# The rows of c and of the maximum as four 32-row matmuls, once per round and ahead of the other products

## The chip, the cores and the metric

The kernel runs on one core of a Trainium2 chip. The metric is the device time of one execution in microseconds (us); lower is better. A profiled execution gives the trace that is read here: TensorE (PE, with its weight loads as PEld), VectorE (DVE), ScalarE (ACT), GpSimd (POOL) and the queue SP, which issues most transfers.

## What is computed

Four layers of attention with a feed-forward block, over 2 sequences of 1024 tokens of width 128, with 16 heads of 64; then a gate from a mixture of 8 experts. The part that matters:

```python
AC = jnp.einsum('bqhd,bkhd->bhqk', q + u, k)
BD = jnp.einsum('bqhd,khd->bhqk', q + v, kr)
prob = jax.nn.softmax((AC + BD) * inv_sqrt_d, axis=-1)
vec = jnp.einsum('bhqk,bkhd->bqhd', prob, val).reshape(b, s_len, H * DH)
h = layer_norm(h + vec @ W_o[i], ln1_g[i], ln1_b[i])
```

The kernel writes AC + BD as (q + u)(k + kr) + c, where c = (v - u) kr depends on the head and the key alone, and takes from it a bound on the maximum of each query's row.

## The kernel before

After the experts there are 8 stages (2 sequences by 4 layers). In a stage the 16 heads go in 8 pairs; a pair holds one head on partitions 0 to 63 and the other on 64 to 127. All products of a pair that need more than single precision of the reduced kind are made in three parts, high by high, low by high and high by low (`k_hi`, `k_lo`, `q_hi`, `q_lo`).

A pair has 16 steps: 2 halves of 512 queries by 8 tiles of 128 keys. Two steps make a round, so a pair has 8 rounds (`d` from 0 to 7), with the first half's queries in rounds 0 to 3. `scores` (L484) makes, for each step, four passes; a pass is two 64-row matmuls side by side, one per head, each into its own bank of the four banks of `sc`: `k_hi q_hi`, `k_lo q_hi`, `k_hi q_lo`, and the rows, `k_row q_row`. On each head's 64 partitions `k_row` has the two parts of c (high and low) and a row of ones, `q_row` two rows of ones and the negated bound of the query's maximum, and zeros below, so this fourth pass adds c and subtracts the maximum. ACT then takes the exponential of a step's two banks at once (L724), and one round later `weighted_values` (L498) multiplies the probabilities with the values into `pv`. DVE and POOL add the probabilities up (L952, L1046, L1053).

The bound on the maximum is made for later queries at the same time: `max_pair` (L467) makes two 64-row matmuls into the two banks of `mxp`, from every fourth query, and DVE reduces them with c (`junk<-mxp,c_all`, L935). There is one `mxp`, so a maximum pair waits until DVE has reduced the pair before it. The table `MAX_AT` puts two maximum pairs into a round: rounds 0 to 2 end the second half of the pair at hand, rounds 3 to 7 belong to the next pair. After eight of them DVE writes `m_hi` (L941), and SP copies the half's row for each head into `q_row` (`max_rows`, L297). The last pair of a stage has no next pair, so its rounds 3 to 7 have no maxima.

After the weighted values, a round has a projection for the next pair or the sums of the exponentials (`BANK_AT`): rounds 0 and 1 project the halves of k (six passes each), 2 and 4 those of q (three passes), rounds 3 and 5 have sums (L505), 6 and 7 nothing. ACT rounds each projection to its high part (L702, L704) and DVE takes the low part from it (L924, L926); on DVE this stands ahead of the next round's reductions. Every engine works in the order of its code, with waits on counted semaphores; nothing is scheduled by a planner. The order on PE within a round is:

```python
if m:
    max_pair(*m[0])
scores(n, 2 * d)
scores(n, 2 * d + 1)
if m:
    max_pair(*m[1])
```

and behind it the weighted values and the projection or the sums. Before the pairs of a stage PE makes the values (with ten maximum pairs of the first pair between), and behind them the output projection and the feed-forward block.

Of the kernel before, what the change touches and what calls it, by code (L numbers as in the profile page):

```python
# [9 lines left out]
HALF = 512  # L10
# [16 lines left out]
def build(nc, a, out_t):  # L27
# [9 lines left out]
    with ctx:  # L37
# [6 lines left out]
        def need(eng, s, count):  # L44
            if count > 0:
                eng.wait_ge(s, count)

        def raw(x):
            return x.bitcast(f32)
# [27 lines left out]
        k_hi = sb("k_hi", [128, 2, SEQ], f32r)  # L77
# [132 lines left out]
        def _(sp):  # L210
# [72 lines left out]
            def load_k_rows(m, l, p):  # L283
                need(sp, st_done, 16 * (m - 1))
                for h in range(2):
                    sp.dma_start(raw(k_row[64 * h:64 * h + 2, m % 2, :]), c_dram[l, 2 * p + h, 1:3, :])\
                        .then_inc(k_row_in[m % 2], 16)
# [6 lines left out]
            def max_rows(m, half):  # L294
                sp.wait_ge(m_done, 2 * m + half + 1)
                for h in range(2):
                    sp.dma_start(raw(q_row[64 * h + 2:64 * h + 3, m % 2, half * HALF:(half + 1) * HALF]),  # L297
                                 raw(m_hi[:, half, h, :])).then_inc(m_row[half], 16)

# [7 lines left out]
            for g in range(STAGES):  # L307
# [5 lines left out]
                if g == 0:  # L313
                    sp.wait_ge(row_ready, 5)
                load_k_rows(n0, l, 0)
# [55 lines left out]
        def _(pe):  # L371
# [85 lines left out]
            def max_pair(m, t):  # L457
# [10 lines left out]
                last.then_inc(mx_mm, 1)  # L468

            def scores(n, step):  # L470
                half, kt, s, r = step // 8, step % 8, n % 2, 2 * (step % 2)
                if step == 0:
                    pe.wait_ge(lo_done, 4 * n + 3)
                    pe.wait_ge(k_row_in[s], 32 * (n // 2 + 1))
                if step == 8:
                    pe.wait_ge(lo_done, 4 * n + 4)
                if kt == 0:
                    pe.wait_ge(m_row[half], 32 * (n + 1))
                need(pe, exp_done, 16 * n + step - 1)
                ks, qs = slice(kt * 128, (kt + 1) * 128), slice(half * HALF, (half + 1) * HALF)  # L480
                for j, (key, query) in enumerate(((k_hi, q_hi), (k_lo, q_hi), (k_hi, q_lo), (k_row, q_row))):
                    for h in range(2):
                        hs = slice(64 * h, 64 * h + 64)
                        last = nc.tensor.matmul(sc[:, r + h, :], key[hs, s, ks], query[hs, s, qs], start=(j == 0), stop=(j == 3))  # L484
                last.then_inc(st_done, 1)
# [46 lines left out]
            for g in range(STAGES):  # L532
# [27 lines left out]
                for p in range(PAIRS):  # L560
                    n = n0 + p
                    for d in range(8):
                        m = [(n + ahead, t) for ahead, t in MAX_AT[d] if p + ahead < PAIRS]
                        if m:
                            max_pair(*m[0])
# [232 lines left out]
        def _(dve):  # L798
# [130 lines left out]
            def max_reduce(m, t):  # L929
# [8 lines left out]
                if t % 8 == 7:  # L938
                    dve.wait_ge(mx_red, 2 * (16 * m + t + 1))
                    need(dve, m_row[half], 32 * m)  # L940
                    nc.vector.tensor_tensor(m_hi[:, half, :, :], mx[:, half, :, :, 0], mx[:, half, :, :, 1],  # L941
                                            ALU.min).then_inc(m_done, 1)
# [66 lines left out]
        def _(pool):  # L1009
# [50 lines left out]
            pool.wait_ge(row_zero, 2)  # L1060
            for h in range(2):
                nc.gpsimd.memset(raw(k_row[64 * h:64 * h + 3, :, :]), 1.0).then_inc(row_ready, 1)
                nc.gpsimd.memset(raw(q_row[64 * h:64 * h + 2, :, :]), 1.0).then_inc(row_ready, 1)
            pool.wait_ge(row_ready, 4)
            pool.sem_inc(row_ready, 1)
# [78 lines left out]
```

## Time and profile before

| | |
|---|---|
| median of 3 runs | 3950.23 us (3942.34 to 3950.97) |
| profiled execution, its own time | 3948.22 us |
| its span | 3946.4 us |
| PE busy | 3557.5 us |
| DVE busy | 2354.2 us |
| POOL busy | 1886.0 us |
| ACT busy | 1658.8 us |
| mean granted clock of PE | 0.959 of full speed |

A line of a timeline has the start in us, the time it took, the engine, the line of the code, the operation, what it writes and reads with the shape, how many instructions were merged, and in brackets the idle time ahead of it with what ended that. Matmuls that lie side by side show as x2 with one start, and the time of a matmul includes its way through the array, so the distance between two starts tells the pace, and not the time that one took.

### The profile page before, as it was taken

What the parts mean: (1) busy time and instruction counts of PE and PEld (TensorE: products, weight loads), DVE (VectorE), ACT (ScalarE), POOL (GpSimd) and SP (SyncE); (2) the same over time, 40 slices, a digit from 0 to 9 for tenths busy, and PEclk for the clock granted to TensorE, in tenths of its full rate; (3) what the DMA queues carried; (4) which work ended last, traced back from release to release, by engine and by line L of the source; (5) the groups of instructions that cost most, each with busy time, mean ns of one, the idle gap of its engine ahead of it and who ended that gap; (6) DMA issues with size and microseconds to landing.
All of it is one profiled execution on the core that took longest, in us unless ns stands there. A gap on an engine that the chain in (4) does not pass through costs nothing.

```text
span 3946.4 us, 52231 instructions
## 1 busy us (share of the span) xinstructions
PE 3557.5 (90%) x18144; PEld 1957.7 (50%) x18144; DVE 2354.2 (60%) x6082; ACT 1658.8 (42%) x2151; POOL 1886.0 (48%) x1479
## 2 busy tenths in 40 slices
PE   5988999799988999789996999889997999979998
PEld 4764554455534555355543555345553555445553
DVE  6875665466645666456654666556664566546664
ACT  4763443344433444244433444334442444334442
POOL 2234655156533566155541565335661555526652
PEclk8999999899998999999998999989998999989999
DMA  3231110211102110211103111021102111021110
GB/s 117 65 119 43 48 41 5 96 37 38 35 26 93 37 38 19 80 49 44 36 3 118 38 37 36 25 93 38 38 19 83 42 47 36 5 95 37 40 34 19
DMA packets 191231, 192.23 MB, mean 49 GB/s; under 512 B 49036, under 2 KB 158736, under 8 KB 189936
## 3 DMA queue, kind: packets, MB, share of 16 engines
q1 hardware_dynamic: 181464, 154.29, 13.2%
q10 hardware_dynamic: 9504, 34.61, 2.2%
q8 instruction: 144, 2.36, 0.2%
q14 instruction: 119, 0.97, 0.1%
HBM read 148.67 MB, written 38.60 MB: 47 GB/s over the span
## 4 chain that ended last, share of the span: by engine, by line
PE 66%; DVE 14%; ACT 6%; issue 3%; POOL 2%; DMA 1%; SPq 0%; ACTq 0%; POOLq 0%; DVEq 0%
PE pv L498 20%; PE sc L484 15%; PE mxp L467 10%; DVE junk L935 8%; PE pj L454 8%; PE pj L505 3%; ACT probs L724 2%; ACT q_hi L704 2%; PE sc L614 2%; PE pv L599 2%; POOL acc L1053 2%; PE pj L599 2%; DVE acc L952 1%; DVE q_lo L926 1%; PE sc L587 1%
## 5 line engine op out<-in xcount | busy, mean ns | idle before, releaser
L935 DVE CUSTOM_DVE_ANT_0 junk<-mxp,c_all 128x512 f32<-128x512 f32 x2048 | 1329.9, 687 | 664.4 <-PE mxp L467 661.9
L1053 POOL TENSOR_TENSOR acc<-acc,probs 128x512 f32<-128x512 f32 x1024 | 1322.7, 1297 | 818.9 <-DVE acc L952 459.3
L724 ACT ACTIVATE probs<-sc 128x1024 f32<-128x1024 f32 x1024 | 998.6, 1024 | 841.6 <-PE sc L484 826.3
L498 PE MATMUL pv<-probs,v_slot 128*64 128x512 f32 x4096 | 990.0, 605 | 0.0
L467 PE MATMUL mxp<-k_hi,q_hi 64*128 64x512 f32 x2048 | 579.2, 558 | 145.6 <-DVE mx L935 89.6
L467 PEld LDWEIGHTS mxp<-k_hi,q_hi 64*128 64x128 f32 x2048 | 321.1, 306 | 555.3 <-DVE mx L935 249.0
L1046 POOL TENSOR_TENSOR acc<-probs 128x512 f32<-128x512 f32 x256 | 323.6, 1286 | 551.2 <-ACT probs L724 551.2
L952 DVE TENSOR_TENSOR acc<-acc,probs 128x512 f32<-128x512 f32 x512 | 404.7, 790 | 130.1 <-ACT probs L724 105.0
L498 PEld LDWEIGHTS pv<-probs,v_slot 128*64 128x64 f32 x4096 | 249.1, 136 | 424.9 <-issue 350.6
L484 PE MATMUL sc<-q_hi,k_hi 64*128 64x512 f32 x2048 | 416.3, 399 | 43.2 <-DMA q_row<-m_hi 43.2
L484 PE MATMUL sc<-q_row,k_row 64*128 64x512 f32 x2048 | 412.4, 393 | 0.0
L484 PE MATMUL sc<-q_hi,k_lo 64*128 64x512 f32 x2048 | 411.7, 394 | 0.0
L484 PE MATMUL sc<-q_lo,k_hi 64*128 64x512 f32 x2048 | 410.2, 391 | 0.0
L484 PEld LDWEIGHTS sc<-q_hi,k_hi 64*128 64x128 f32 x2048 | 208.0, 196 | 98.6 <-issue 61.7
L924 DVE TENSOR_TENSOR k_lo<-pj,k_hi 128x512 fp32r<-128x512 f32 x120 | 83.0, 692 | 276.2 <-ACT k_hi L702 276.2
L484 PEld LDWEIGHTS sc<-q_lo,k_hi 64*128 64x128 f32 x2048 | 199.7, 187 | 40.6
L484 PEld LDWEIGHTS sc<-q_row,k_row 64*128 64x128 f32 x2048 | 199.7, 186 | 40.1
L484 PEld LDWEIGHTS sc<-q_hi,k_lo 64*128 64x128 f32 x2048 | 198.4, 187 | 38.8
L714 ACT ACTIVATE srow<-pj 128x512 f32<-128x512 f32 x128 | 76.7, 599 | 280.2 <-PE pj L505 280.2
L702 ACT ACTIVATE k_hi<-pj 128x512 fp32r<-128x512 f32 x120 | 71.7, 597 | 265.9 <-PE pj L454 265.9
L926 DVE SCALAR_TENSOR_TENSOR q_lo<-pj,u_cols,q_hi 128x512 fp32r<-128x512 f32 x112 | 84.1, 751 | 166.1 <-ACT q_hi L704 166.1
L1034 POOL TENSOR_TENSOR w_hi<-w_raw,zeros 128x384 fp32r<-128x384 f32 x64 | 64.3, 1005 | 224.1 <-DMA w_raw<-in_W_r 171.6
(198 smaller groups left out, 3571.6 us busy)
## 6 DMA issues: line engine op xcount, KB each, us to landing
c_all<-c_scratch SPq DMA_DIRECT2D x128, 512.0 KB, 4.9
v_scratch<-big ACTq DMA_DIRECT2D x64, 512.0 KB, 2.6
v_slot<-v_scratch SPq DMA_DIRECT2D x64, 512.0 KB, 4.1
big<-route_scratch SPq DMA_DIRECT2D x8, 1024.0 KB, 7.2
w_raw<-in_W_qkv SPq DMA_DIRECT2D x64, 128.0 KB, 2.2
w_raw<-in_W_r SPq DMA_DIRECT2D x64, 64.0 KB, 2.1
big<-in_W_qkv SPq DMA_DIRECT2D x8, 512.0 KB, 3.9
w_o<-in_W_o SPq DMA_DIRECT2D x8, 512.0 KB, 6.5
```

The source lines that it names most:

```text
L454: last = nc.tensor.matmul(dst, wt[:, k, :], x[:, cols], start=(j == 0), stop=(j == len(ops) - 1))
L467: last = nc.tensor.matmul(mxp[:, h, :], queries, k_hi[hs, s, c * HALF:(c + 1) * HALF], start=True, stop=True)
L484: last = nc.tensor.matmul(sc[:, r + h, :], key[hs, s, ks], query[hs, s, qs], start=(j == 0), stop=(j == 3))
L498: last = nc.tensor.matmul(pv[64 * h:64 * h + 64, :], v_slot[:, s, kt, 64 * h:64 * h + 64], probs[:, step % 4, h, :], start=(kt == 0), stop ...
L505: last = nc.tensor.matmul(pj[64 * h:64 * h + 64, :], ones[:, :], acc[:, half, h, :], start=True, stop=True)
L599: last = nc.tensor.matmul(acc_bank[o % 2], w_o[:, o // 2, :], vecT[:, o // 2, (o % 2) * HALF:(o % 2 + 1) * HALF], start=(o < 2), stop=(o > ...
L724: nc.scalar.activation(probs[:, step % 4, :, :], sc[:, r:r + 2, :], ACT.Exp, scale=SCALE).then_inc(exp_done, 1)
L926: nc.vector.scalar_tensor_tensor(q_lo[:, m % 2, cs], src, u_cols[:, p:p + 1], raw(q_hi[:, m % 2, cs]), op0=ALU.add, op1=ALU.subtract).then ...
L935: nc.vector.tensor_tensor_reduce(junk[:, h, :], mxp[:, h, :], c_all[:, s, h, c * HALF:(c + 1) * HALF], -1.0, 3.0e38, ALU.add, ALU.min, mx[ ...
L952: nc.vector.tensor_tensor(acc[:, half, 0, :], acc[:, half, 0, :], probs[:, step % 4, 0, :], ALU.add).then_inc(add_done[half][0], 1)
L1046: nc.gpsimd.tensor_tensor(acc[:, half, h, :], probs[:, 2 * d % 4, h, :], probs[:, (2 * d + 1) % 4, h, :], ALU.add).then_inc(add_done[half] ...
L1053: nc.gpsimd.tensor_tensor(acc[:, half, h, :], acc[:, half, h, :], probs[:, step % 4, h, :], ALU.add).then_inc(add_done[half][h], 1)
```

## The change

The fourth pass leaves `scores`. A new function, `row_scores`, makes the rows of both steps of a round at once: `k_row` and `q_row` now hold the same three rows four times, at partitions 0, 32, 64 and 96, and four 32-row matmuls, one for each head and step, go each into its own bank of `sc`. This function stands first in the round, ahead of the first maximum pair, and opens the accumulation that `scores` closes. With it the waits for the rows of c and of the maximum, and for the exponentials, move to the start of the round; the exponentials of both steps of the round before must be done, where each step waited for its own banks. SP loads the key rows and the maximum's rows four times instead of two, and POOL sets ones at the start at four places.

```diff
             def load_k_rows(m, l, p):
                 need(sp, st_done, 16 * (m - 1))
-                for h in range(2):
-                    sp.dma_start(raw(k_row[64 * h:64 * h + 2, m % 2, :]), c_dram[l, 2 * p + h, 1:3, :])\
+                for r in range(4):
+                    sp.dma_start(raw(k_row[32 * r:32 * r + 2, m % 2, :]), c_dram[l, 2 * p + r // 2, 1:3, :])\
                         .then_inc(k_row_in[m % 2], 16)
...
                 sp.wait_ge(m_done, 2 * m + half + 1)
-                for h in range(2):
-                    sp.dma_start(raw(q_row[64 * h + 2:64 * h + 3, m % 2, half * HALF:(half + 1) * HALF]),
-                                 raw(m_hi[:, half, h, :])).then_inc(m_row[half], 16)
+                for r in range(4):
+                    sp.dma_start(raw(q_row[32 * r + 2:32 * r + 3, m % 2, half * HALF:(half + 1) * HALF]),
+                                 raw(m_hi[:, half, r // 2, :])).then_inc(m_row[half], 16)
...
+            def row_scores(n, d):
+                half, s = d // 4, n % 2
+                if d == 0:
+                    pe.wait_ge(k_row_in[s], 64 * (n // 2 + 1))
+                if d % 4 == 0:
+                    pe.wait_ge(m_row[half], 64 * (n + 1))
+                need(pe, exp_done, 16 * n + 2 * d)
+                for r in range(4):
+                    rs, kt = slice(32 * r, 32 * r + 32), 2 * (d % 4) + r % 2
+                    nc.tensor.matmul(sc[:, 2 * (r % 2) + r // 2, :], k_row[rs, s, kt * 128:(kt + 1) * 128],
+                                     q_row[rs, s, half * HALF:(half + 1) * HALF], start=True, stop=False)
+
             def scores(n, step):
...
-                    pe.wait_ge(k_row_in[s], 32 * (n // 2 + 1))
...
-                if kt == 0:
-                    pe.wait_ge(m_row[half], 32 * (n + 1))
-                need(pe, exp_done, 16 * n + step - 1)
...
-                for j, (key, query) in enumerate(((k_hi, q_hi), (k_lo, q_hi), (k_hi, q_lo), (k_row, q_row))):
+                for j, (key, query) in enumerate(((k_hi, q_hi), (k_lo, q_hi), (k_hi, q_lo))):
...
-                        last = nc.tensor.matmul(sc[:, r + h, :], key[hs, s, ks], query[hs, s, qs], start=(j == 0), stop=(j == 3))
+                        last = nc.tensor.matmul(sc[:, r + h, :], key[hs, s, ks], query[hs, s, qs], start=False, stop=(j == 2))
...
                         m = [(n + ahead, t) for ahead, t in MAX_AT[d] if p + ahead < PAIRS]
+                        row_scores(n, d)
                         if m:
                             max_pair(*m[0])
```

On PE, a round before, from the end of a projection to the weighted values:

```order
L454 MATMUL pj<-h_hi,w_lo 128x512
L467 MATMUL mxp<-k_hi,q_hi 128x512 x2
L484 MATMUL sc<-q_hi,k_hi 128x512 x2
L484 MATMUL sc<-q_hi,k_lo 128x512 x2
L484 MATMUL sc<-q_lo,k_hi 128x512 x2
L484 MATMUL sc<-q_row,k_row 128x512 x2
L484 MATMUL sc<-q_hi,k_hi 128x512 x2
L484 MATMUL sc<-q_hi,k_lo 128x512 x2
L484 MATMUL sc<-q_lo,k_hi 128x512 x2
L484 MATMUL sc<-q_row,k_row 128x512 x2
L467 MATMUL mxp<-k_hi,q_hi 128x512 x2
L498 MATMUL pv<-probs,v_slot 64x512 x4
```

The same round on PE now (L479 is `row_scores`, L492 `scores`):

```order
L454 MATMUL pj<-h_hi,w_lo 128x512
L479 MATMUL sc<-q_row,k_row 128x512 x4
L467 MATMUL mxp<-k_hi,q_hi 128x512 x2
L492 MATMUL sc<-q_hi,k_hi 128x512 x2
L492 MATMUL sc<-q_hi,k_lo 128x512 x2
L492 MATMUL sc<-q_lo,k_hi 128x512 x2
L492 MATMUL sc<-q_hi,k_hi 128x512 x2
L492 MATMUL sc<-q_hi,k_lo 128x512 x2
L492 MATMUL sc<-q_lo,k_hi 128x512 x2
L467 MATMUL mxp<-k_hi,q_hi 128x512 x2
L506 MATMUL pv<-probs,v_slot 64x512 x4
```

Two row passes left the stretch between the two maximum pairs, where six score passes remain, and the four row matmuls stand together ahead of the first maximum pair.

On SP, where the rows of the maximum for the next pair are issued, before:

```order
L275 DMA w_raw<-in_W_r 128x128
L297 DMA q_row<-m_hi 1x128x4 x2
L280 DMA c_all<-c_scratch 128x1024 x2
L286 DMA k_row<-c_scratch 2x1024 x2
L291 DMA v_slot<-v_scratch 128x8x128
```

And now:

```order
L275 DMA w_raw<-in_W_r 128x128
L297 DMA q_row<-m_hi 1x128x4 x4
L280 DMA c_all<-c_scratch 128x1024 x2
L286 DMA k_row<-c_scratch 2x1024 x4
L291 DMA v_slot<-v_scratch 128x8x128
```

The order on SP is the same; the maximum's rows and the key rows are four transfers each instead of two.

## Rows read from the trace of the kernel before

**Rows 1.** The page, part 1: busy us (share of the span) xinstructions.
```profile
PE 3557.5 (90%) x18144; PEld 1957.7 (50%) x18144; DVE 2354.2 (60%) x6082; ACT 1658.8 (42%) x2151; POOL 1886.0 (48%) x1479
```
**Rows 2.** The list of waits: engine line waited for, us, times, longest us.
```profile
PE mxp L467 <- DVE mx L935: 89.6, 240, 1.5
...
PE mxp L467 <- ACT q_hi L704: 43.5, 56, 0.8
...
PE sc L484 <- DMA q_row<-m_hi: 43.2, 8, 6.2
```
**Rows 3.** PE in order of time, first pair of the first stage and its end.
```profile
307.50 0.80 PE L484 MATMUL sc<-q_hi,k_hi 64*128 64x512 f32 x2 [5.84 <-DMA q_row<-m_hi]
...
320.20 0.62 PE L467 MATMUL mxp<-k_hi,q_hi 64*128 64x512 f32 x2
...
322.90 0.63 PE L467 MATMUL mxp<-k_hi,q_hi 64*128 64x512 f32 x2 [0.23 <-DVE mx L935]
...
327.07 0.62 PE L467 MATMUL mxp<-k_hi,q_hi 64*128 64x512 f32 x2 [0.78 <-ACT q_hi L704]
...
329.37 0.47 PE L467 MATMUL mxp<-k_hi,q_hi 64*128 64x512 f32 x2
...
343.16 0.62 PE L467 MATMUL mxp<-k_hi,q_hi 64*128 64x512 f32 x2
343.62 0.40 PE L484 MATMUL sc<-q_hi,k_hi 64*128 64x512 f32 x2
...
345.45 0.41 PE L467 MATMUL mxp<-k_hi,q_hi 64*128 64x512 f32 x2
...
347.90 0.62 PE L467 MATMUL mxp<-k_hi,q_hi 64*128 64x512 f32 x2 [0.18 <-DVE mx L935]
...
350.16 0.44 PE L467 MATMUL mxp<-k_hi,q_hi 64*128 64x512 f32 x2
...
352.39 0.63 PE L467 MATMUL mxp<-k_hi,q_hi 64*128 64x512 f32 x2
```
**Rows 4.** DVE in order of time, the same pair.
```profile
322.15 0.69 DVE L935 CUSTOM_DVE_ANT_0 junk<-mxp,c_all 128x512 f32<-128x512 f32 x1
...
328.46 0.69 DVE L935 CUSTOM_DVE_ANT_0 junk<-mxp,c_all 128x512 f32<-128x512 f32 x1
...
343.82 0.69 DVE L935 CUSTOM_DVE_ANT_0 junk<-mxp,c_all 128x512 f32<-128x512 f32 x1 [1.97 <-PE mxp L467]
...
344.44 0.69 DVE L935 CUSTOM_DVE_ANT_0 junk<-mxp,c_all 128x512 f32<-128x512 f32 x1
```
**Rows 5.** PE in order of time, rounds without maxima, last pair of the first stage.
```profile
646.39 0.49 PE L484 MATMUL sc<-q_hi,k_hi 64*128 64x512 f32 x2
646.73 0.39 PE L484 MATMUL sc<-q_hi,k_lo 64*128 64x512 f32 x2
646.96 0.40 PE L484 MATMUL sc<-q_lo,k_hi 64*128 64x512 f32 x2
...
650.30 0.50 PE L484 MATMUL sc<-q_hi,k_hi 64*128 64x512 f32 x2
```
**Rows 6.** PE in order of time, output projection: a 32-row product between 128-row ones.
```profile
669.72 0.49 PE L587 MATMUL sc<-rrow,sel 32*128 32x512 f32 x1
670.14 1.12 PE L599 MATMUL pj<-big,w_o 128*128 128x512 f32 x2
```
**Rows 7.** The page, part 5: the exponentials' group, busy us, mean ns | idle before.
```profile
L724 ACT ACTIVATE probs<-sc 128x1024 f32<-128x1024 f32 x1024 | 998.6, 1024 | 841.6 <-PE sc L484 826.3
```
**Rows 8.** SP in order of time, the maximum's rows in the first two pairs.
```profile
302.73 1.23 SPq L297 DMA_DIRECT2D q_row<-m_hi  x2
...
348.01 1.12 SPq L297 DMA_DIRECT2D q_row<-m_hi  x2
```
**Rows 9.** These transfers (tile m_hi) from 380 to 640 us, and from 1290 to 1640.
```profile
DMA to landing us min/median/max: 1.9/1.9/2.0
...
DMA to landing us min/median/max: 1.9/2.2/3.1
```

More of the change, by code:

```diff
@@ L313, in _ @@
                 if g == 0:
-                    sp.wait_ge(row_ready, 5)
+                    sp.wait_ge(row_ready, 9)
                 load_k_rows(n0, l, 0)
@@ L939, in max_reduce @@
                     dve.wait_ge(mx_red, 2 * (16 * m + t + 1))
-                    need(dve, m_row[half], 32 * m)
+                    need(dve, m_row[half], 64 * m)
                     nc.vector.tensor_tensor(m_hi[:, half, :, :], mx[:, half, :, :, 0], mx[:, half, :, :, 1],
@@ L1060, in _ @@
             pool.wait_ge(row_zero, 2)
[L1061 to L1064, printed above, removed]
+            for r in range(4):
+                nc.gpsimd.memset(raw(k_row[32 * r:32 * r + 3, :, :]), 1.0).then_inc(row_ready, 1)
+                nc.gpsimd.memset(raw(q_row[32 * r:32 * r + 2, :, :]), 1.0).then_inc(row_ready, 1)
+            pool.wait_ge(row_ready, 8)
             pool.sem_inc(row_ready, 1)
```

## The prediction

> **What bounds the kernel now.** I read the page's busy times first, then the list of waits, then the order of time on PE, DVE and SP in the first stage, and took one round apart. PE is busy for nine tenths of the span [rows 1], so products taken from PE should shorten it. But the waits [rows 2] say that PE is held by others at fixed places: 240 times a maximum pair waits for DVE's reduction of the pair before it, 56 times for ACT's q_hi, and 8 times, once a stage, the scores wait for the rows of the maximum. 56 is the number of pairs that have a next pair to prepare (7 in each of 8 stages), and 240 is a little over 4 times that: the same four places in every such pair. I number the rounds of a pair 0 to 7 and call the two maximum pairs of a round m0 and m1; there is one buffer for both (mxp), so m1 cannot start before m0 is reduced.
>
> **One round, taken apart** (us). Round 6 [rows 3]: m0 at 343.16, first score pass at 343.62, so 0.46; eight passes of 0.23 (the spacing of [rows 5], 646.73 to 646.96); m1 at 345.45, which is 2.29 after m0. DVE [rows 4]: m0's first reduction starts at 343.82 (0.66 after m0) and its second ends at 344.44 + 0.69 = 345.13. So m1 came 0.32 after the reduction. Where it does wait, it comes 0.06 after it (322.15 + 0.69 = 322.84, m1 at 322.90). The soonest m1 can follow m0 is therefore 0.66 + 1.31 + 0.06 = 2.03, and PE's own way with six passes is 0.46 + 6 x 0.23 = 1.84. This is the point on which the forecast turns: of two passes taken from between m0 and m1 (0.46), only 2.29 - 2.03 = 0.26 come back; the rest becomes a wait for DVE.
>
> **What the change adds per round: the row block.** As many matmuls as before, four, but as one pass of four side by side in place of two passes of two, and ahead of m0. Two costs are not in the trace as such. First, the pass of four: two side by side take 0.23, and a pass of two twice would be 0.46; I take 0.23: the two of a pass share it already, each on rows and a bank of its own, and the four do the same. Second, the change of shape from 32 rows to the 64 rows of m0. The nearest row is a lone 32-row product between 128-row ones [rows 6]: 669.72 to 670.14, 0.42, that is 0.23 and 0.19 for weights that could not be loaded ahead and for the way out. A first pass of scores behind another shape shows the way in by itself: 646.39 to 646.73, 0.34 instead of 0.23. So the block costs 0.42, between 0.23 (no cost of shape) and 0.65 (0.42 and a second pass of two). m0's own way in, 0.46 instead of 0.23, is paid now and stays.
>
> The Trainium skill ("TensorE: Matmul & The Clock Gate", Part 3, measured speedup) gives four 32-row tiles of 512 columns 3.07 times the speed of one, so that four take 4/3.07 = 1.3 of one. By that page the pass would be 0.30 and the block 0.49, and the sum below would rise by 232 x 0.07 = 16 us; the sum goes by the rows.
>
> **Round by round, in the pairs 2 to 7 of a stage (48 pairs).**
> - Rounds 0 and 4: m0 follows at once. +0.42 - 0.26 = +0.16 each, 0.32 a pair, 15.4 us. The first pair of a stage has it in round 4: 8 x 0.16 = 1.3.
> - Rounds 1, 2, 5: m1 is late today. The chain is projection, ACT's k_hi or q_hi, DVE's low half, then m0's reduction (round 2: m0 at 320.20, m1 at 322.90 with 0.23 of wait). The block fits: 0.42 + 1.84 = 2.26 is under 2.70, and m0's reduction, whose first half starts at 322.15 - 0.62 = 321.53, needs m0 by 320.87, against 320.62. No change. If the block took 0.65, m0 would come at 320.85, which just fits, and m1 by PE's way at 322.69.
> - Round 3: PE waits 0.78 for q_hi ahead of m0 (327.07); the block lies inside this. m1 was at 329.37, m0's reduction ends at 328.46 + 0.69, so m1 moves to 329.21: -0.16, in 56 pairs -9.0.
> - Rounds 6 and 7 hang together: round 7's m0 waits for DVE (347.90, 0.18 of wait), whose work of round 6 (m0, two additions, m1) starts 0.42 later. So m0 of round 7 comes at 348.32; by PE's own way the block would start at 347.72 + 0.16 = 347.88 and end at 348.30, in time. Then 2.03 to m1, 350.35 instead of 350.16: +0.19, in 56 pairs 10.6.
>
> **The last pair of a stage.** Three rounds with maxima and no projection: +0.16 each. Five without: 0.42 - 0.46 = -0.04 each (the way in to the scores stays). 8 x (0.48 - 0.20) = 2.2. The new wait, that the block needs both exponentials of the round before, I cost at nothing. It is covered by the weighted values and their change of shape: from 646.39 the second exponential of the round ends about 0.34 + 0.46 + 0.2 + 2.05 = 3.1 later (an estimate: two at ACT's 1.02 [rows 7], and 0.2 between engines), and the next round starts after 3.9. Without this cover, 0.5 in each of the 40 rounds would be 20 us.
>
> **SP.** Two more transfers per half of maximum rows, four instead of two on the key rows. Two take SP 1.12 to 1.23 [rows 8]. Queued behind them on SP are the c and v loads of the next pair, which have most of a pair's time. At the stage's start nothing covers them: the scores start when the rows land (307.50, 5.84 of wait [rows 3]), so two more issues cost 1.2; and m0, which now runs within that wait, comes behind the block, at a lower granted clock: 0.42 + 0.46 - 0.46 at full clock, some 0.6 here. 8 x 1.8 = 14.4 (bounds 3, the block alone, and 20, issue and clock both worse). In later pairs: issue at 348.01, second one 0.56 later, landing 1.9 after it [rows 9], 350.5, against a round start at 352.39: 1.9 spare. Two more issues and the DVE's delay (0.42, less the 0.19 by which the round itself moves) leave 0.5. In the third stage landing takes up to 3.1 [rows 9], and there, and in the stage with the same layer, 14 pairs may wait 0.3 to 0.6: 5 us (bounds 0 and 20).
>
> **Sum.** 15.4 + 1.3 - 9.0 + 10.6 + 2.2 + 14.4 + 5 = +40 us on the profiled execution's 3948.2, so 3988 (the runs' median, 3950.2, would give 3990).
>
> **Rivals.**
> (a) The change of shape costs nothing and m0's weights load beside the block. PE does load the next pass's weights ahead within one shape. In this trace every change of shape shows the opposite, from 128 to 32 rows and back too [rows 6]. Then the block is 0.34, m0 loses 0.23, and m1 follows 1.80 after it. Rounds 0 and 4: 0.34 + 1.80 - 2.29 = -0.15; rounds 6 and 7: +0.11 - 0.46 = -0.35; round 3 as above, since its weights are q_hi itself; last pair -0.15 x 3 and -0.23 x 5. That is -14.4 - 1.2 - 19.6 - 9.0 - 12.8 + 14 = -43, 3905. It decides for faster from the point where block and m0's load have together lost 0.21 in the 232 rounds of (b), (40 + 8)/232. The Trainium skill ("TensorE: Matmul & The Clock Gate", Part 3, the mechanism) has the queue pull a weight load ahead when the row groups differ or the load goes to the background buffer; that is this rival, and no row here shows it across shapes. Chance 0.13.
> (b) The four do not run side by side, but two and two. Nothing in the trace has four. The block is 0.65 and is bare in 3 rounds of 48 pairs, 3 of 8 first pairs and 8 of 8 last pairs, 232 rounds: +53, 4041. Chance 0.08.
> (c) The change does nothing that can be seen: the block at 0.33 (-0.09 x 232 = -21), the stage's start at 3 instead of 14.4, no late rows: 40 - 21 - 11 - 5 = +3, 3951. Chance 0.11.
>
> **How the numbers follow.** Forecast 3988, chance 0.68, between 3965 (the block at 0.33) and 4010 (the pass of four at 0.30). 8 in 10: 3940 to 4042, which takes in (b) and (c) and leaves (a) out. A measurement of this kernel tells about 0.2%, 8 us, from no change. Faster by that: 0.13, from (a), and 0.02 of (c); within it 0.09 of (c); slower: the forecast and (b), 0.76.
>
> **What would show it.** Right, if m0 starts 0.42 after the block, the list of waits has m1 behind DVE's reduction in all rounds with maxima (some 480 instead of 240 waits: 8 in each of 56 pairs, 3 in each of 8), the wait for q_hi ahead of m0 falls under 0.4, and the wait for the maximum's rows is near 7 us per stage. Wrong, if m0 starts 0.23 behind the block with no load bare, if the block's four weight loads stand one behind the other, or if waits for exponentials stand ahead of the block. If m1's waits stay at four places a pair, the sum has lost its main term.

## The result and the profile after

The changed kernel takes 4077.76 us (median of 6 runs, 4051.85 to 4132.26), the kernel before 3947.45 (6 runs, 3942.34 to 3950.97). The ratio is 1.0326 [1.0291, 1.0361], so the change costs 130 us; 40 were forecast. The profiled execution is the longest of the runs, 4132.26, with a span of 4130.5; what sets it apart is the granted clock, told below.

The page of the changed kernel, part 1 (busy us, share of the span, instructions), and the list of waits (engine, line, what is waited for, us, times, longest), as in [rows 1] and [rows 2]:

```profile
PE 3742.1 (91%) x18144; PEld 1870.5 (45%) x18144; DVE 2325.5 (56%) x6082; ACT 1654.5 (40%) x2151; POOL 1891.9 (46%) x1483
```

```profile
PEld mxp L467 <- DVE mx L944: 323.5, 536, 1.1
...
PE mxp L467 <- DVE mx L944: 77.9, 219, 0.6
...
PE sc L479 <- DMA q_row<-m_hi: 67.8, 9, 8.9
...
PE mxp L467 <- ACT q_hi L713: 19.3, 56, 0.3
```

The same list of the kernel before has, for PE's weight loads:

```profile
PEld mxp L467 <- DVE mx L935: 249.0, 318, 1.5
```

PE got longer, not shorter: 3742 us busy instead of 3557 for the same number of matmuls. Its own waits for DVE fell a little. What grew is the waits of its *weight loads* for DVE, from 318 to 536. That is the row on which the result turns.

PE in the order of time, rounds 2 and 3 and then 6 and 7 of the first pair, as in [rows 3] (start, time, engine, line, what it writes and reads, and in brackets the idle time ahead):

```profile
327.91 0.51 PE L479 MATMUL sc<-q_row,k_row 32*128 32x512 f32 x4
328.35 0.63 PE L467 MATMUL mxp<-k_hi,q_hi 64*128 64x512 f32 x2
...
330.61 0.63 PE L467 MATMUL mxp<-k_hi,q_hi 64*128 64x512 f32 x2 [0.25 <-DVE mx L944]
...
333.93 0.50 PE L479 MATMUL sc<-q_row,k_row 32*128 32x512 f32 x4
334.77 0.62 PE L467 MATMUL mxp<-k_hi,q_hi 64*128 64x512 f32 x2 [0.34 <-ACT q_hi L713]
...
351.24 0.51 PE L479 MATMUL sc<-q_row,k_row 32*128 32x512 f32 x4
351.67 0.62 PE L467 MATMUL mxp<-k_hi,q_hi 64*128 64x512 f32 x2
352.13 0.40 PE L492 MATMUL sc<-q_hi,k_hi 64*128 64x512 f32 x2
...
353.70 0.62 PE L467 MATMUL mxp<-k_hi,q_hi 64*128 64x512 f32 x2
354.25 1.94 PE L506 MATMUL pv<-probs,v_slot 128*64 128x512 f32 x8
356.12 0.50 PE L479 MATMUL sc<-q_row,k_row 32*128 32x512 f32 x4
356.55 0.62 PE L467 MATMUL mxp<-k_hi,q_hi 64*128 64x512 f32 x2
...
358.59 0.62 PE L467 MATMUL mxp<-k_hi,q_hi 64*128 64x512 f32 x2
359.14 1.94 PE L506 MATMUL pv<-probs,v_slot 128*64 128x512 f32 x8
361.01 0.50 PE L479 MATMUL sc<-q_row,k_row 32*128 32x512 f32 x4
```

The row block takes 0.43 (351.24 to 351.67; 0.44 at 327.91), and m1 follows m0 by 2.03 (351.67 to 353.70), both as forecast. But then the weighted values come 0.55 after m1 (353.70 to 354.25). In the kernel before they came 0.33 after it in the rounds whose m1 did not wait, and 0.55 in those whose m1 did:

```profile
322.90 0.63 PE L467 MATMUL mxp<-k_hi,q_hi 64*128 64x512 f32 x2 [0.23 <-DVE mx L935]
323.46 1.94 PE L498 MATMUL pv<-probs,v_slot 128*64 128x512 f32 x8
...
345.45 0.41 PE L467 MATMUL mxp<-k_hi,q_hi 64*128 64x512 f32 x2
345.78 1.94 PE L498 MATMUL pv<-probs,v_slot 128*64 128x512 f32 x8
```

The weight loads of m1 say why. First the kernel before, round 6, then the changed one, the same round (PEld in the order of time):

```profile
344.99 0.19 PEld L484 LDWEIGHTS sc<-q_row,k_row 64*128 64x128 f32 x2
345.22 0.32 PEld L467 LDWEIGHTS mxp<-k_hi,q_hi 64*128 64x128 f32 x2
```

```profile
353.05 0.20 PEld L492 LDWEIGHTS sc<-q_lo,k_hi 64*128 64x128 f32 x2
353.70 0.31 PEld L467 LDWEIGHTS mxp<-k_hi,q_hi 64*128 64x128 f32 x2 [0.45 <-DVE mx L944]
```

Before, m1's weights went in at 345.22, beside the last score pass, 0.23 ahead of m1's start at 345.45. Now they go in at 353.70, at m1's own start: the wait for DVE stands ahead of the load too, so the load has nothing beside it (a bare load, from here on). m1's row reads 0.62 instead of 0.41, and everything behind it is 0.22 later. The Trainium skill ("TensorE: Matmul & The Clock Gate", Part 2) says that PE's queue pulls weight loads ahead of matmuls in flight. The trace agrees for an m1 that is free to go (345.22), and shows the load of an m1 that waits at m1's own start (353.70).

By round, from one m0 to the next in a middle pair of a stage (us):

| round | 0 | 1 | 2 | 3 | 4 | 5 | 6 | 7 | pair |
|---|---|---|---|---|---|---|---|---|---|
| before | 6.10 | 6.71 | 6.86 | 5.42 | 5.39 | 6.13 | 4.74 | 4.50 | 45.85 |
| after | 6.48 | 6.72 | 6.43 | 5.86 | 5.77 | 6.13 | 4.88 | 4.89 | 47.16 |

That is 1.31 us a pair. For whole stages I take three marks on PE: from the last selection product of one output projection to the first weighted values (the start of a stage, its first wait for the maximum's rows within), from there to the first selection product of the next output projection (the pairs), and from there to its last one (the projection). Summed over the 8 stages:

| us | start | pairs | projection |
|---|---|---|---|
| before | 947.7 | 2805.0 | 149.6 |
| after | 982.8 | 2882.3 | 222.6 |
| difference | +35.1 | +77.3 | +73.0 |

The three sum to 185 us; the two spans differ by 184. Part of the first column is paid once, in the first stage: POOL now sets ones at four places instead of two, four more fills of 1.8 us each, and behind them it splits the weights (x_split) that PE needs for the values. PE in the changed kernel, and then in the kernel before:

```profile
277.53 0.80 PE L561 MATMUL sc<-x_split,h_hi 128*128 128x512 f32 x1 [8.89 <-POOL x_split L1086]
```

```profile
274.92 0.51 PE L553 MATMUL sc<-x_split,h_hi 128*128 128x512 f32 x1 [1.43 <-POOL x_split L1077]
```

PE's wait there grew by 7.5 us, which had no term in the forecast. Nor had the third column. The first stage's end in the changed kernel shows what it holds: PE in the order of time, and then stretches of time (length, busy us and count of PE, PEld, DVE, ACT, POOL, the granted clock, DMA share, GB/s), which answers to [rows 6]:

```profile
683.49 1.07 PE L513 MATMUL pj<-acc,ones 128*64 128x512 f32 x2 [1.00 <-POOL acc L1062]
684.50 1.20 PE L596 MATMUL sc<-rrow,sel 32*128 32x512 f32 x4
685.87 2.05 PE L608 MATMUL pv<-big,w_o 128*128 128x512 f32 x2 [0.17 <-DVE big L1001]
687.85 0.79 PE L596 MATMUL sc<-rrow,sel 32*128 32x512 f32 x1
688.57 2.08 PE L608 MATMUL pj<-big,w_o 128*128 128x512 f32 x2
```

```profile
600.00:680.00 80.00, 78.50 (x444) 37.08 (x444) 44.72 (x111) 37.08 (x43) 49.61 (x38) 1.00 0.05 10
...
685.90:723.20 37.30, 37.30 (x42) 11.43 (x43) 11.38 (x18) 0.00 (x0) 1.99 (x2) 0.50 0.02 6
...
1657.00:1681.00 24.00, 23.31 (x50) 8.03 (x50) 12.64 (x20) 0.60 (x1) 2.45 (x3) 1.00 0.04 10
```

The kernel before, the same place in its first stage:

```profile
668.70:690.00 21.30, 21.30 (x44) 7.14 (x44) 11.99 (x19) 0.00 (x0) 1.99 (x2) 1.00 0.04 11
```

From 685.9 on PE's granted clock is 0.50, that is 1.2 GHz in place of 2.4, after 80 us at 1.00 in which PE was busy for 78.5. A selection product and its output product take 2.7 instead of 1.48, and the projection lasts 33.3 instead of 18.7. This (a fall, from here on) happens in 5 of the 8 stages of the profiled execution and in none of the kernel before; the stretch at 1657, the end of the third stage, stayed at 1.00. The runs of the changed kernel spread by 80 us, those of the kernel before by 9, and the mean clock goes with the time (4051.85 at 0.960, 4074.15 at 0.952, 4132.26 at 0.938).

### The profile page after: what moved, and what is told of

It reads as the page before. It is cut to its first block, busy times and chain, and to the rows that moved or that the text cites. A ratio compares the mean times of both kernels' runs of the same rounds, so it can differ in the third digit from the quotient of the medians.

```text
span 4130.5 us, 52555 instructions
## 1 busy us (share of the span) xinstructions
PE 3742.1 (91%) x18144; PEld 1870.5 (45%) x18144; DVE 2325.5 (56%) x6082; ACT 1654.5 (40%) x2151; POOL 1891.9 (46%) x1483
## 4 chain that ended last, share of the span: by engine, by line
PE 68%; DVE 15%; ACT 5%; issue 2%; POOL 2%; DMA 1%; SPq 0%; POOLq 0%; DVEq 0%; ACTq 0%
PE pv L506 22%; PE mxp L467 12%; PE sc L492 10%; DVE junk L944 8%; PE pj L454 7%; PE sc L479 3%; PE pj L513 3%; PE pv L608 2%; PE pj L608 2%; DVE q_lo L935 2%; ACT q_hi L713 2%; PE sc L623 2%; ACT k_hi L711 2%; POOL acc L1062 2%; DVE k_lo L933 1%
## 5 line engine op out<-in xcount | busy, mean ns | idle before, releaser
L467 PE MATMUL mxp<-k_hi,q_hi 64*128 64x512 f32 x2048 | 642.9, 624 | 108.9 <-DVE mx L944 77.9
L961 DVE TENSOR_TENSOR acc<-acc,probs 128x512 f32<-128x512 f32 x512 | 375.2, 733 | 132.4 <-ACT probs L733 107.0
L492 PE MATMUL sc<-q_hi,k_hi 64*128 64x512 f32 x2048 | 411.0, 396 | 0.0
L492 PE MATMUL sc<-q_lo,k_hi 64*128 64x512 f32 x2048 | 410.5, 395 | 0.0
L492 PE MATMUL sc<-q_hi,k_lo 64*128 64x512 f32 x2048 | 410.3, 395 | 0.0
L479 PE MATMUL sc<-q_row,k_row 32*128 32x512 f32 x2048 | 261.2, 499 | 68.8 <-DMA q_row<-m_hi 67.8
L479 PEld LDWEIGHTS sc<-q_row,k_row 32*128 32x128 f32 x2048 | 99.2, 183 | 381.2 <-issue 361.4
L492 PEld LDWEIGHTS sc<-q_hi,k_hi 64*128 64x128 f32 x2048 | 205.8, 196 | 31.5 <-issue 9.8
L492 PEld LDWEIGHTS sc<-q_lo,k_hi 64*128 64x128 f32 x2048 | 196.8, 186 | 42.1
L492 PEld LDWEIGHTS sc<-q_hi,k_lo 64*128 64x128 f32 x2048 | 195.9, 186 | 43.5
L1001 DVE TENSOR_TENSOR big<-sc,big 128x512 f32<-128x512 f32 x128 | 86.0, 690 | 164.3 <-PE sc L596 139.1
```

The costliest lines, as they stand in the source:

```text
L467: last = nc.tensor.matmul(mxp[:, h, :], queries, k_hi[hs, s, c * HALF:(c + 1) * HALF], start=True, stop=True)
L479: nc.tensor.matmul(sc[:, 2 * (r % 2) + r // 2, :], k_row[rs, s, kt * 128:(kt + 1) * 128], q_row[rs, s, half * HALF:(half + 1) * HALF], sta ...
L961: nc.vector.tensor_tensor(acc[:, half, 0, :], acc[:, half, 0, :], probs[:, step % 4, 0, :], ALU.add).then_inc(add_done[half][0], 1)
```

## The experiments

### The rows left out

Does PE have anything to gain from fewer passes, and is a waiting m1 dear without any new shape? The kernel before, with the row pass taken away:

```diff
-                for j, (key, query) in enumerate(((k_hi, q_hi), (k_lo, q_hi), (k_hi, q_lo), (k_row, q_row))):
+                for j, (key, query) in enumerate(((k_hi, q_hi), (k_lo, q_hi), (k_hi, q_lo))):
...
-                        last = nc.tensor.matmul(sc[:, r + h, :], key[hs, s, ks], query[hs, s, qs], start=(j == 0), stop=(j == 3))
+                        last = nc.tensor.matmul(sc[:, r + h, :], key[hs, s, ks], query[hs, s, qs], start=(j == 0), stop=(j == 2))
```

> The kernel before, with the pass of the rows left out of the scores altogether (so c and the maximum are missing from them; the exponential's scale is divided by 64 to keep its results finite). Two passes of 0.23 fewer in each of 512 rounds and nothing in their place. Theory: in the rounds where m1 follows m0 without a projection between, DVE's reduction then ends last; m1 follows m0 by 2.03 instead of 2.29, and since it waits, its own weights load bare, so that it takes 0.55 instead of 0.33 to the weighted values. A round 0 or 4 gains 0.04, rounds 1, 2 and 5 nothing; only the last pair's rounds without maxima gain 0.46 each. In all 20 to 30 us, 3917 to 3927. Rival, that PE's own work sets the time and the row block is what costs in the changed kernel: 512 x 0.46 = 236 us less, some 3710. If the first holds, no placing of the rows can win more than these 30 us.

Measured: 3926.42 (8 runs), 0.9947 [0.9932, 0.9962], by the ratio 21 us less than before. PE lost 1024 passes, and 1024 x 0.23 would be 236 us. In the trace (PE, round 6 of the first pair):

```profile
345.62 0.62 PE L467 MATMUL mxp<-k_hi,q_hi 64*128 64x512 f32 x2
...
347.65 0.62 PE L467 MATMUL mxp<-k_hi,q_hi 64*128 64x512 f32 x2
348.21 1.94 PE L498 MATMUL pv<-probs,v_slot 128*64 128x512 f32 x8
```

2.03 from m0 to m1, and 0.56 from m1 to the weighted values, with no 32-row matmul anywhere in the round. So both numbers belong to the wait for DVE and not to the new shape: of the 0.46 taken from between m0 and m1 only 0.26 is gained, and the bare load takes 0.22 of that. A middle pair is 45.70 instead of 45.85. With DVE as it is, this is about the most that the change could have gained if its block were free.

### The block behind m0

If m0 goes first, its reduction runs beside the block, and m1 should not wait. The changed kernel with two lines exchanged:

```diff
-                        row_scores(n, d)
                         if m:
                             max_pair(*m[0])
+                        row_scores(n, d)
```

> The changed kernel with the row block behind the first maximum pair instead of ahead of it; nothing else differs. Theory (m1's wait for DVE and its bare weights are what costs): the block then lies between m0 and m1, m1 follows m0 by about 2.47 (way out 0.09, block 0.43, way in 0.10) against 2.03 that DVE needs, does not wait, and comes 0.33 ahead of the weighted values. Rounds 0, 3, 4 and 7 cost 0.17 each against the kernel before instead of 0.4, a pair 46.5 instead of 47.2 (45.85 before). About 3947 + 56 x 0.67 + 15 for the stage's starts = 4000, and more where the clock falls at a stage's end. Rival (the block costs by itself, wherever it is): a pair stays at 47.2, 4045 to 4080.

Measured: 4035.2 (4 runs, 4021.38 to 4062.67), 1.0223 [1.018, 1.0267]. PE, round 6 of the first pair:

```profile
350.61 0.62 PE L467 MATMUL mxp<-k_hi,q_hi 64*128 64x512 f32 x2
351.16 0.50 PE L479 MATMUL sc<-q_row,k_row 32*128 32x512 f32 x4
351.60 0.50 PE L492 MATMUL sc<-q_hi,k_hi 64*128 64x512 f32 x2
...
353.10 0.39 PE L467 MATMUL mxp<-k_hi,q_hi 64*128 64x512 f32 x2
353.42 1.94 PE L506 MATMUL pv<-probs,v_slot 128*64 128x512 f32 x8
```

m1 is at 0.39 and the weighted values follow it by 0.32: the load is covered again. A middle pair is 46.55, 0.61 less than with the block ahead, though m1 now follows m0 by 2.49. It is still 0.70 over the kernel before, because the block stands between two changes of shape: m0 to block is 0.55, block to scores 0.44, and the scores' way in 0.34. The pairs' sum is 2845.1, 40 over before, and one stage of the profiled execution fell to the half clock.

### SP's transfers alone

The kernel before, with the four copies of the key rows and of the maximum's rows that the change needs; the added copies meet zeros in the 64-row passes (shown is the edit for the maximum's rows, that for the key rows is of the same kind):

```diff
-                for h in range(2):
-                    sp.dma_start(raw(q_row[64 * h + 2:64 * h + 3, m % 2, half * HALF:(half + 1) * HALF]),
-                                 raw(m_hi[:, half, h, :])).then_inc(m_row[half], 16)
+                for r in range(4):
+                    sp.dma_start(raw(q_row[32 * r + 2:32 * r + 3, m % 2, half * HALF:(half + 1) * HALF]),
+                                 raw(m_hi[:, half, r // 2, :])).then_inc(m_row[half], 16)
```

> The kernel before with the changed kernel's transfers alone: key rows and the maximum's rows go to four places, while the products stay as before (the two further copies meet zeros in the other operand). Theory: only the starts of the stages are late, the wait for the maximum's rows there grows from 5.4 to 7 or 8 us; 8 times 2 to 3, so 3963 to 3972, rounds unchanged (a pair 45.85). Rival, that transfers, by being late within the stages too, make up most of the 130 us: over 4000, with waits for the rows in many pairs.

Measured: 3960.47 (10 runs, 3952.27 to 3975.13), 1.0036 [1.0021, 1.0052], 10 us more by the medians and 14 by the ratio. By the three marks the starts are 957.1 (+9.4) and the pairs 2807.2 (+2.2). So the two more transfers at a stage's start cost some 1.2, which is what their issue takes on SP (2.52 for four against 1.23 for two in [rows 8]), and the later pairs lose nearly nothing. The 9.4 are rough: the starts of two kernels further down, with POOL's addition and with the other scale, come to 953.7 and 949.8, though nothing that stands at the starts differs from the kernel before but the scale of the second.

### Half of DVE's reduction

If the lost time is DVE's reduction coming last, a shorter reduction should make the change free or better. Both kernels with the reduction over 256 of the 512 columns (so the maximum is taken from half of the keys' columns), and with the extra product of the next experiment so that the clock stays up:

```diff
-                    nc.vector.tensor_tensor_reduce(junk[:, h, :], mxp[:, h, :], c_all[:, s, h, c * HALF:(c + 1) * HALF],
+                    nc.vector.tensor_tensor_reduce(junk[:, h, 0:256], mxp[:, h, 0:256], c_all[:, s, h, c * HALF:c * HALF + 256],
```

> The kernel before with each maximum reduction over 256 of its 512 columns (so the bound on the maximum is taken from half of the keys; the exponential's scale is divided by 64 to keep its results finite), and with one more product in the wait for POOL at each stage's end, as in the run named filler. This is the measure for the next run. DVE's chain between m0 and m1 is shorter by some 0.5, so the waits for DVE in rounds 1, 2 and 5 go, and m1 comes 2.30 after m0 everywhere: a pair falls from 45.85 to about 44, 3840 to 3870.

> The changed kernel with the same two edits: reductions over 256 of 512 columns (the exponential's scale divided by 64), and the product in the wait at each stage's end. Theory: what made the change slower in the rounds is DVE's reduction of m0, which ends last when two passes less lie ahead of m1. With half the reduction m1 follows m0 by 1.84 without a wait and comes 0.33 ahead of the weighted values, so the row block costs 0.43 and saves 0.46, and it hides in the wait for q_hi in round 3. Then a pair takes 0.03 x 7 + 0.4 = 0.6 less than in half_reduce_before: the changed kernel is the faster one, by 10 to 30 us after the later starts of the stages. Rival, that the block's change of shape is what costs: half_reduce stays 50 us or more slower than half_reduce_before.

Measured: 3796.12 (0.9618 [0.9604, 0.9632]) for the kernel before with this edit, lower than the 3840 expected since the starts gain as well (947.7 to 905.1), and 3794.67 (0.9616 [0.9601, 0.963]) for the changed one. A reduction is now 0.42 instead of 0.69. PE in the changed kernel with it:

```profile
349.39 0.51 PE L479 MATMUL sc<-q_row,k_row 32*128 32x512 f32 x4
349.82 0.62 PE L467 MATMUL mxp<-k_hi,q_hi 64*128 64x512 f32 x2
...
351.67 0.40 PE L467 MATMUL mxp<-k_hi,q_hi 64*128 64x512 f32 x2
352.00 1.94 PE L506 MATMUL pv<-probs,v_slot 128*64 128x512 f32 x8
```

The block still takes 0.43, but m1 follows m0 by 1.85, which is PE's own way, and its load is covered (0.33). With DVE out of the way the change takes 21.3 us *off* the pairs (2697.4 to 2676.1) where it put 77 on. The total shows nothing of it, because the starts of the stages give it back: 905.1 to 926.6, +21.5. So the change is not bad by itself. In the kernel as it is, DVE takes its gain and asks for a bare load on top, and at the starts it pays some 20 us here (and 17 in the next experiment), POOL's fills among them.

### The clock: the wait for POOL filled

PE's last wait ahead of the fall is the 1.00 for POOL's last sum (0.81 in the kernel before). The changed kernel with one more product, whose result nobody reads, between the last sums of the two heads:

```diff
-            def sums(n, half):
+            def sums(n, half, fill=False):
                 for h in range(2):
+                    if fill and h == 1:
+                        nc.tensor.matmul(mxp[0:64, 0, :], v_slot[:, n % 2, 7, 0:64], probs[:, 3, 0, :], start=True, stop=True)
```

> The changed kernel with one more product (the last one of the weighted values made again, its result not used) in the wait at the end of each stage, where the sums stand 1.0 us for POOL. Theory: the granted clock falls in the output projection of some stages (in 5 of 8 of the profiled execution, 17.6 us each) because PE stands idle just ahead of it; with the wait filled the clock stays, and the kernel takes 4040 to 4055, less than without the added work. Rival, that the clock falls because four 32-row products in one pass leave PE with less to do over all rounds: the clock falls in some stages as now, 4070 to 4130.

Measured: 4046.57 (4 runs, 4041.97 to 4050.3), 1.0243 [1.0227, 1.0258]. The spread of the runs is down to 8 us, and no stage of the profiled execution has a fall: the projections sum to 149.6, the pairs to 2882.5, and the starts to 964.9. This is the change without the clock: +77.5 and +17.2, together 95 of the 96 us by which it is slower. The five starts behind a fall are also longer, by 14.9 together, so one fall costs about (73.0 + 14.9)/5 = 17.6 us, and the 31 us between the two medians are between one and two falls a run. The longest run fits: 4132.26 less five falls is 4044.3, inside the range of the runs with the filled wait.

The same product with m0 ahead of the block:

> The changed kernel with the row block behind the first maximum pair and with the product in the wait at each stage's end: the two edits that helped by themselves. Theory: they add up, since they act at different places. m0_first without a fall of the clock is 4026 - 17.6 = 4008 by its profiled execution, which had one; so 4003 to 4015, all runs close together, and still slower than before, since a pair takes 46.55 against 45.85 (39 us) and the starts of the stages are later. Rival, that m0_first's spread has another cause: 4025 to 4040.

Measured: 4002.22 (4 runs, 4001.06 to 4014.85), 1.0147 [1.0129, 1.0166]. The two edits add up, with the pairs at 2844.4, and the kernel before stays ahead.

### The clock: a longer wait without the block

Is the longer idle time enough? The kernel before with one more addition on POOL ahead of its last sum of each stage:

```diff
+                nc.gpsimd.tensor_tensor(pad[:, :], zeros[:, 0:128], zeros[:, 0:128], ALU.add)
                 row_sums(n0 + 7, 7)
```

> The kernel before with one small addition more on POOL (128 x 128, into a tile that nothing reads) ahead of its last two additions of each stage, so that PE's wait for POOL at the stage's end grows from 0.8 to some 1.1. Theory: this idle time, of 1.0 in the changed kernel, is what lets the granted clock fall in the output projection; then some of the 8 stages lose 17.6 us here too, 3965 to 4050, with runs that differ by such steps. Rival, that the fall comes from the four 32-row products: the kernel loses only the delay, 8 x 0.3, and stays within 3945 to 3960.

Measured: 3955.63 (10 runs, 3949.32 to 3958.87), 1.0016 [1.0007, 1.0026]. PE waits longer than in the changed kernel and its clock stays up in all 8 stages:

```profile
PE pj L506 <- POOL acc L1054: 9.2, 8, 1.2
```

9.2/8 = 1.15 a stage. The kernel without rows waited 1.4 there and kept its clock too. So a wait of this length is not enough by itself.

### The clock: the block in some pairs only

The changed kernel with the 64-row passes of before in the last pair of each stage, and the reverse, the kernel with the block in the last pair alone; both with POOL's addition. In these two, the pairs with 64-row passes add c and subtract the maximum twice.

```diff
+                old = n % PAIRS == PAIRS - 1
...
-                for j, (key, query) in enumerate(((k_hi, q_hi), (k_lo, q_hi), (k_hi, q_lo))):
+                ops = [(k_hi, q_hi), (k_lo, q_hi), (k_hi, q_lo)] + [(k_row, q_row)] * old
+                for j, (key, query) in enumerate(ops):
...
-                        row_scores(n, d)
+                        if p + 1 < PAIRS:
+                            row_scores(n, d)
```

> The changed kernel, with the last pair of each stage in the order of before: 64-row passes for the rows, within the scores (on four copies of the rows this counts c and the maximum twice in that pair; the exponential's scale is divided by 64). POOL has the small addition of pool_delay at each stage's end, so that PE's wait there is at least as long as in the changed kernel. Waits of 1.15 and 1.4 for POOL brought no fall of the clock in pool_delay and no_rows, so idle time alone is not its cause. Theory: the four 32-row products of the last pair's rounds, ahead of the wait, are the other half; then the clock does not fall in the output projection here, and the kernel takes 4040 to 4055. Rival, that the seven pairs ahead or the timing are enough: falls as in the changed kernel, 4060 to 4130 with steps of 17.6.

> The reverse: the order of before in all pairs but the last of each stage, and the row block of the changed kernel in the last pair alone, with the same addition on POOL (c and the maximum count twice in the seven other pairs; scale divided by 64). Theory: the block in the last pair and the wait for POOL together let the clock fall in some of the stages: some 3970 (10 for the transfers, 3 for POOL, 5 for the last pair's rounds) and one to five times 17.6, 3985 to 4060, with runs that differ by such steps. Rival, that the last pair has nothing to do with it: 3965 to 3975, runs close together.

Measured: 4113.11 (4073.07 to 4122.89), 1.0408 [1.0356, 1.0461], without blocks in the last pair, and 4018.96 (4005.72 to 4055.79), 1.0178 [1.0149, 1.0206], with blocks in it alone. Both fall: in 2 and in 5 of the 8 stages of the profiled executions, and by their times the other runs of the first (4110 to 4123, the profiled one 4073) probably fell more often. PE in the first, at the end of its first stage, and the waits for POOL of the second:

```profile
682.52 1.07 PE L522 MATMUL pj<-acc,ones 128*64 128x512 f32 x2 [1.15 <-POOL acc L1072]
...
684.89 1.73 PE L618 MATMUL pv<-big,w_o 128*128 128x512 f32 x2 [0.17 <-DVE big L1011]
...
687.27 2.08 PE L618 MATMUL pj<-big,w_o 128*128 128x512 f32 x2
```

```profile
PE pj L522 <- POOL acc L1072: 10.9, 8, 1.4
```

So the theory that it takes blocks just ahead of the wait is out: with a last pair of the old form the clock fell too, though the last block lay a whole pair back.

These two kernels use another scale in the exponential (a 64th). The kernel before with the addition and that scale, as a control:

```diff
-                nc.scalar.activation(probs[:, step % 4, :, :], sc[:, r:r + 2, :], ACT.Exp, scale=SCALE).then_inc(exp_done, 1)
+                nc.scalar.activation(probs[:, step % 4, :, :], sc[:, r:r + 2, :], ACT.Exp, scale=SCALE / 64).then_inc(exp_done, 1)
```

> The control for the two runs before: the kernel before with the small addition on POOL (pool_delay) and with the exponential's scale divided by 64, as in last_pair_old and last_pair_new, but with no 32-row block anywhere. Both of those had falls of the clock in the output projection (2 and 5 of 8 stages in their profiled executions), whichever pairs had the blocks. Theory: the blocks, in whichever pair of the stage, are the other half of the cause beside the wait; then there is no fall here, 3950 to 3960, runs close together. Rival, that the changed data of the probabilities let the clock fall: falls here too, 3970 to 4050, and the two runs before say nothing of the blocks.

Measured: 3952.52 (6 runs, 3946.97 to 3958.89), 1.0022 [1.0006, 1.0039], no fall. So the scale by itself does not bring one. Together, one profiled execution each; the last two columns have the time, in us, from the clock's rise to 1.00 early in a stage's first pair to the end of PE's wait for POOL, in the stages that kept the clock and in those that fell:

| kernel | blocks in | PE's wait for POOL, a stage | stages at half clock | kept the clock at | fell at |
|---|---|---|---|---|---|
| before | no pair | 0.81 (1.01 in one stage) | 0 of 8 | 353.7 to 355.1 | |
| before, POOL's addition | no pair | 1.15 | 0 of 8 | 353.7 to 355.5 | |
| before, addition and scale | no pair | 1.16 | 0 of 8 | 353.7 to 355.4 | |
| before, rows left out | no pair | 1.4 | 0 of 8 | 350.1 to 352.2 | |
| changed | all pairs | 1.0 | 5 of 8 | 364.2 to 365.0 | 362.9 to 363.1 |
| changed, block behind m0 | all pairs | 1.0 | 1 of 8 | 358.1 to 359.1 | 359.7 |
| changed, last pair old | seven pairs | 1.15 | 2 of 8 | 363.4 to 364.2 | 362.5, 362.9 |
| changed, block in the last pair alone | last pair | 1.4 | 5 of 8 | 354.3 to 355.6 | 355.9 to 356.7 |
| changed, wait filled | all pairs | 0.15 | 0 of 8 | 362.9 to 364.6 | |

The rise that this is counted from, as stretches of time in the first stage of the changed kernel (0.50, then 1.00, from 320.57 on; the end of the wait at 683.49 is 362.9 behind it):

```profile
318.00:320.55 2.55, 2.55 (x10) 1.61 (x7) 1.31 (x4) 1.36 (x2) 0.88 (x1) 0.50 0.04 6
320.60:323.00 2.40, 2.40 (x17) 1.54 (x17) 1.07 (x2) 0.61 (x2) 1.59 (x2) 1.00 0.00 0
```

Shown is that the fall needs the open wait: with it filled, two stages kept their clock at 362.9 and 363.0, where the changed kernel lost it in all five between 362.9 and 363.1. That it needs the blocks is not shown. All 13 falls come 1.7 to 2.7 us behind the end of the wait, and within each kernel the stages that fell and those that did not, with the same blocks and waits of nearly the same length, differ in the time of the last two columns. No stage without blocks had its wait at such a time: theirs end at 355.5 or sooner, and every fall has 355.9 or more. So the blocks may act on the clock, or they may only make the stage longer, so that the wait comes at another time. Which of the two it is stays open, as no run keeps this time and leaves the blocks out.

## Why the prediction was right and where it was wrong

The sign and the main mechanism held, the size did not: 4077.76 lies above the range that ended at 4042. The 130 us are 77 in the pairs (forecast: 15.4 + 1.3 - 9.0 + 10.6 + 2.2, which is 20.5, and 5 for late rows), 17 at the starts (forecast 14.4; 7.5 of the 17 are POOL's fills, no term), and between 31 and 36 at the half clock (no term): 31 by the kernel with the filled wait, 36 as what is left.

- **The block at 0.42** held, with 0.43 to 0.44. The Trainium skill ("TensorEngine Tiling (Array Packing)", Key Properties) says that a change of tiling mode drains TensorE; the block agrees, as it takes 0.2 more than the 0.23 of a pass among its like. The four do lie side by side, so rivals (a), no cost of the shape, and (b), two and two, are both out, as is the pass of four at 0.30, with a block of 0.49, and (c), nothing to be seen, is out by the result.
- **m1 no sooner than 2.03 after m0** held to the hundredth, in the changed kernel and in the one without rows.
- **The term that failed: "only 2.29 - 2.03 = 0.26 come back; the rest becomes a wait for DVE"**, with +0.42 - 0.26 = +0.16 for rounds 0 and 4. The step counts what a waiting m1 loses up to its start, and not what it loses behind it. An m1 that waits has its weights loaded only then, and the weighted values come 0.55 after it instead of 0.33. So rounds 0 and 4 cost 0.38 each (0.16 + 0.22, as the table of rounds shows), and rounds 6 and 7 together 0.53 instead of 0.19: two loads less 0.10, since round 7's m0 no longer waits for DVE. Round 3's gain of 0.16 is eaten too (rounds 2 and 3 together +0.01). That is 1.31 a pair instead of 0.35. The trace of before had it: its rounds 1, 2 and 5, whose m1 waited, show 0.55 (322.90 to 323.46), and its round 6 shows 0.33 (345.45 to 345.78). The prediction took the second price of the same change, m0's 0.46 instead of 0.23, from that trace, but asked for this price of a load that isn't covered only where the shape changes, not where a wait stands ahead.
- **Rounds 1, 2 and 5 free** held for 1 and 5 (6.72, 6.13); round 2 is even shorter by 0.43, which round 3 gives back.
- **The wait for q_hi** falls to 0.34 of 0.78 with the block in it, as forecast. The wait of the block for the exponentials is covered, as argued: PE's list has none, and its weight loads have 16, 13.0 us in all, for 512 blocks.
- **"Some 480 waits of m1 for DVE"** is right for the weight loads (536 with those of the stage's start) and not for PE's own list (219): where the load takes up the wait, the matmul's row shows no idle time at all. Who looks at PE's list alone, as I announced, would have thought the term absent.
- **The starts** came to 17.2 us without the clock's falls. POOL's fills are 7.5 of them, once, which the sum left out; that leaves some 10 for what the sum put at 14.4, so that the two totals come near each other is luck. SP's transfers alone are 9.4, near the 8 x 1.2 of the sum, but rough. The late rows cost 2.2 in the later pairs instead of 5. The 67.8 us of waiting for rows, 8.5 a stage where 7 was forecast and against 43.2 in all before [rows 2], overstate it, since m0 of the first pair no longer stands ahead of this wait.
- **The clock** had no term. In the trace of before the projections are 18.7 in all 8 stages, so nothing there asked for one.

## What to carry to other kernels

When a change turns a matmul that ran without waiting into one that waits, price two things: how late it starts, and its weight load, which was beside other work and now stands bare; look for the same matmul elsewhere in the trace in a round where it already waits, and take the distance to the *next* instruction from there. Read waits for PE's weight loads and not only those for its matmuls. Removing passes from an engine that is 90% busy gains little where another engine's answer ends last: 1024 passes left out here were worth 21 us of 236.

## What the runs showed of the hardware that was not expected

A matmul whose wait was still open had its weights loaded at its own start (353.70) instead of 0.23 ahead of it (345.22 for 345.45), which costs 0.22 us.

The granted clock fell to 0.50 at a stage's end after a wait of PE of only 1.0 us, and stayed there for 37.3 us in which PE was busy for all 37.30. Waits of 1.15 and 1.4 us at the same place in the program did not do this in kernels without the 32-row blocks, but they came sooner after the clock's last rise (350.1 to 355.5 us against 355.9 to 363.1 for the falls), so what the blocks do to it is open. One product in the wait kept the clock at 1.00 with them. One fall cost about 17.6 us here, and how many a run has decides most of the 80 us between the fastest and the slowest run of the changed kernel.
